# One-hots of eight steps by one VectorE operation, register tables as 16-bit rows, and a third chunk at the opening of layer 4

## The chip, the cores and the metric

The kernel runs on one core of a Trainium2 chip. Its time is the device time in microseconds (us) of one execution, and the figure of the kernel before is the median of three runs. The engines named below are TensorE (PE in the profile, with its weight loads as PEld), VectorE (DVE), ScalarE (ACT), GpSimd (POOL) and SyncE (SP, which here starts most transfers and releases the steps of the first stage). A name with q behind it, such as SPq or PEldq, is the engine's own queue of instructions that are not arithmetic.

## The reference

The input is a graph of 3125 nodes with 256 features and 50,000 edges, sorted by destination. Destinations are drawn as 3125·u², so that low-numbered nodes have many edges and high-numbered nodes few. Cut to what is computed:

```
deg  = count of edges into each node + 1;  dinv = 1/sqrt(deg)
conv(h, W, b) = dinv * (A + I) (dinv * (h W)) + b
h  = relu(conv(x, W1, b1));  h = relu(conv(h, W2, b2));  h = conv(h, W3, b3)
x1 = layernorm(x + h)
n  = x1 W_neigh, each row keeping only its 32 largest values
y  = layernorm(x1 + x1 W_self + (A n) / max(deg - 1, 1))
```

A[d, s] counts the edges from s to d. The three convolutions are called layers 1 to 3 here, and the last aggregation, A n, layer 4.

## The kernel before, in words

**Stage 1 makes A in SBUF from the edge list, by counting.** Nodes are cut into 158 windows of 20 destinations and 25 tiles of 125 sources. The edges are cut into 391 groups of 128, one edge to a partition. A step is a pair of a window and a group that meet, and there are 548 of them (NSTEP). For each step one matmul adds to a bank of PSUM: its weights are `lohot`, a 128x128 one-hot of the source's place in its tile (125 columns, and three more columns for sums), and its moving operand is `keyhot`, a 128x500 one-hot of source tile and place in the window. Both are rings of 8 (RING), so VectorE may be at most eight steps ahead of TensorE (semaphore `s_cnt` counts finished steps). VectorE makes every `keyhot` (L744) and the even steps' `lohot` (L742), and GpSimd the odd steps' `lohot` (L520), each by one comparison of a row of numbers with a per-partition scalar.

TensorE takes the bank of each step from a register. It loads registers for 32 steps (LOADS) at a time from the table `bank_at`, 32-bit integers in a tile of its own, at L1045; this is one TENSOR_LOAD on its own queue, ahead of the step's matmul. The steps are in addition released four at a time by SP (`s_go`), which loads from the 16-bit table `gate_at` how many windows must be free (L385, released at L390). ScalarE copies two windows at a time out of PSUM to A (L583, 79 of them), clears their banks (L588) and frees them; the number of steps that it has to wait for comes from the 16-bit table `ends_at` (L578). Both 16-bit tables lie in the tile `DG`: `gate_at` begins where `DG` begins, and `ends_at` 552 bytes further on. Eight banks hold eight windows, so TensorE can be four pairs of windows ahead of ScalarE. When the last pair is out, ScalarE moves the rows of sums by DMA (L594), and TensorE begins layer 1.

**Layers 1 to 4** each run over seven chunks of target tiles (`chunk(i)`: tiles 1-4, tile 0, 5-8, 9-12, and so on; two chunks alternate in a loop after the first three) and within each over seven groups of source tiles (`aggregate`, `agg_group`, L1077 for layers 1 and 2, L1087 for 3 and 4). Between two groups TensorE does the next part of other chunks, which the function `between(q)` chooses. In layer 3 the work between groups is the normalisation's transposes (`transpose_x1`, L1187), the product with the weights of self and neighbour (`self_and_neighbour`, L1199), and then VectorE finds the 32 largest of each row (L981, L987, in four rounds), ScalarE and GpSimd write the sparse rows in two parts (L661, L556), and these are the operand of layer 4.

**The opening of layer 4.** Its groups 0 to 5 are ready before its last one, since group 6 is the sparse rows of the last chunk, which are only being made. So TensorE first aggregates chunk 0 and chunk 1 over groups 0 to 5 (with the last chunk's transposes put after group 1 of chunk 0, and its products after groups 2 and 3), waits for the last sparse rows, and then does group 6 of both, which begins with the subtraction of the tile's own rows (L1110). Chunk 2 follows after them, over all groups at once, two tiles at a time. Chunks alternate between PSUM banks 0-1 and 2-3 for aggregation; banks 4 and 5 take the transposes, 6 and 7 the products. VectorE takes each pair of tiles out (L916), computes mean and variance (L923, L928), GpSimd the reciprocal root (L532, L534), VectorE scales (L910) and SP stores (L473) and loads the next chunk's residual (L431).

Of the kernel before, what the change touches and what calls it, by code (L numbers as in the profile page):

```python
# [50 lines left out]
NS = PIECES * PS  # L51
BANKS = 8
RING = 8
GATE = 4
LOADS = 32
NOWHERE = 32000
# [26 lines left out]
def groups_of(p):  # L83

    return range(max(0, p * PS - NW + 1) // 128, min(GK - 1, ((p + 1) * PS - 1) // 128) + 1)


def chunk(i):
# [28 lines left out]
def gnn(nc, x, src, dst, w1, b1, w2, b2, w3, b3, wself, wneigh, out):  # L117
    def sb(name, shape, dt):
        return nc.alloc_sbuf_tensor(name, shape, dt).ap()
# [14 lines left out]
    S = SX[:, 0:XS0].bitcast(F32)  # L134
    X = SX[:, XS0:XS0 + NT * 2 * D]
    Xf = SX[:, XS0:].bitcast(F32).rearrange("p (t d) -> p t d", d=D)
    W = sb("W", [128, HB, 2 * D], F32)
    W3 = sb("W3", [128, HB, D], F32)
    W1p = sb("W1p", [128, HB, 2, D], F16)
    sums = sb("sums", [3 * NT, N], F16)  # L140
    DG = sb("DG", [128, CT * TR], F32)
    B12 = sb("B12", [128, 2, D], F32)
# [7 lines left out]
    deg, dinv, sdeg, rdeg, rneigh = (tabs[0:TR, i, :] for i in range(5))  # L150
    rdeg1 = tabs[0:TR, 6, :]
    mhalf = tabs[0:TR, 5, :]
    bank_at = sb("bank_at", [1, NS], I32)
    lohot = sb("lohot", [128, RING, 128], F16)
    stats = sb("stats", [128, CT, 6], F32)
    mv = sb("mv", [128, CT, 2], F32)
    rstd = sb("rstd", [128, CT], F32)
# [18 lines left out]
    o += RING * KEYS  # L176
    iota_key = S.bitcast(F16)[:, o:o + KEYS]
    o += KEYS
    iota_lo = S.bitcast(F16)[:, o:o + 126]
    o += 126  # L180
    steptab = SX[:, o:o + 4 * NS].bitcast(F32).rearrange("p (q s) -> p q s", q=2)
    o += 4 * NS
    assert o <= XS0, o
    NGATE = NS // GATE
    gate_at = DG[0:1, 0:NGATE].bitcast(U16)[:, 0:NGATE]
    ends_at = DG[0:1, NGATE:NGATE + NW // 2].bitcast(U16)[:, 0:NW // 2]


    o = 0
# [40 lines left out]
    s_tlo = sem("step_lo_columns_ready")  # L230
    s_tab = sem("step_tables_ready")
    s_hots = sem("step_one_hots_ready")
    s_plo = sem("pool_lo_one_hots_ready")
    s_go = sem("steps_may_go")
    s_cnt = sem("step_counted")
    s_free = sem("window_banks_free")
# [111 lines left out]
    with nc.Block() as block:  # L348
# [133 lines left out]
        def _(pool):  # L482
            done = [0]

            def link(ins):
# [18 lines left out]
            pool.sem_inc(s_pc, 1)  # L504
            link(pool.iota(iota_key, pattern=[[1, KEYS]], base=1, channel_multiplier=0,
                           allow_small_or_imprecise_dtypes=True))
            link(pool.iota(iota_lo, pattern=[[1, 126]], base=0, channel_multiplier=0,
                           allow_small_or_imprecise_dtypes=True))

            link(pool.memset(lohot[:, :, TR:128], 0.0))  # L510
            for c, (p0, p1) in enumerate(((0, 32), (32, 64), (64, 128))):
                link(pool.memset(lohot[p0:p1, :, TR + c:TR + c + 1], 1.0))
            pool.sem_inc(s_pc, 1)

            for s in range(1, NSTEP, 2):
                if s % PS == 1:
                    pool.wait_ge(s_tlo, s // PS + 1)
                if s >= RING:
                    pool.wait_ge(s_cnt, s - RING + 1)
                pool.tensor_scalar(lohot[:, s % RING, 0:TR], iota_lo[:, 0:TR], steptab[:, 1, s:s + 1], None,  # L520
                                   ALU.is_equal).then_inc(s_plo, 1)

            for n, (a, b) in enumerate(POWERS):
                pool.wait_ge(s_degc, 1 if b <= SUMS[3] else 2)
# [40 lines left out]
        def _(act):  # L565
            for p in range(PIECES):
                act.wait_ge(s_places, p + 1)
                act.activation(steptab[:, 1, p * PS:(p + 1) * PS], P[:, KB[p], PS:2 * PS], ACT.Copy
                               ).then_inc(s_tlo, 1)


# [106 lines left out]
        def _(dve):  # L678
# [58 lines left out]
            def hots(s):  # L737

                if s >= RING:
                    dve.wait_ge(s_cnt, s - RING + 1)  # L740
                if s % 2 == 0:
                    dve.tensor_scalar(lohot[:, s % RING, 0:TR], iota_lo[:, 0:TR], steptab[:, 1, s:s + 1], None,  # L742
                                      ALU.is_equal)
                dve.tensor_scalar(keyhot[:, s % RING, :], iota_key, steptab[:, 0, s:s + 1], None,  # L744
                                  ALU.is_equal).then_inc(s_hots, 1)

            dve.wait_ge(s_pc, 2)
            for p in range(PIECES):
                dve.wait_ge(s_places, p + 1)
                dve.tensor_tensor(tmpk[:, piece(p)], P[:, WB[p], 0:PS], iota_s[:, piece(p)], ALU.is_equal)  # L750
                link(dve.scalar_tensor_tensor(nb[0:1, piece(p)], P[0:1, WB[p], PS:2 * PS], float(BANK),
                                              iota512[0:1, piece(p)], ALU.mult, ALU.subtract))
                dve.tensor_scalar(fl[0:1, piece(p)], nb[0:1, piece(p)], BANK * (BANKS - 1) / 2, TURN, ALU.add, ALU.add)
                dve.wait_ge(s_tlo, p + 1)
                link(dve.scalar_tensor_tensor(steptab[:, 0, piece(p)], P[:, KB[p], 0:PS], 1.0, tmpk[:, piece(p)],
                                              ALU.add, ALU.mult))
                dve.scalar_tensor_tensor(bank_at[0:1, piece(p)], fl[0:1, piece(p)], TURN, nb[0:1, piece(p)],
                                         ALU.subtract, ALU.subtract).then_inc(s_tab, 1)
                if p < PIECES - 1:
                    for s in range(p * RING // 2, (p + 1) * RING // 2):  # L760
                        hots(s)
# [234 lines left out]
            def layer4(i, k):  # L996
                def ready(h):

                    if k < 2:
                        dve.wait_ge(s_used, 3 * NC * NC + 2 * NC - 1 + k)  # L1000
                    else:
                        dve.wait_ge(s_used, 3 * NC * NC + 2 * NC * (i - 1) + NC * (h + 1))

                dve.wait_ge(s_xr[k % 2], len(ROWS) * (16 * (4 - k % 2) + 8 * (i + 2 - k % 2)))
                normalise(i, k, PAIRS + pairs_before(i), 2 * ((3 * NC + k) % 2), rneigh, ready, k >= 2)

            chunks(dve, layer4)

# [1 line left out]
        def _(pe):  # L1010
# [31 lines left out]
            for s in range(NSTEP):  # L1042
                if s % LOADS == 0:
                    n = min(LOADS, NSTEP - s)
                    _, bank = nc.values_load_multi_w_load_instructions(  # L1045
                        bank_at[0:1, s:s + n], engines=[mybir.EngineType.PE], min_val=0, max_val=BANK * (BANKS - 1),
                        skip_runtime_bounds_check_because="banks are numbered modulo BANKS")
                if s % GATE == 0:
                    pe.wait_ge(s_go, s // GATE + 1)
                pe.wait_ge(s_hots, s + 1)  # L1050
                if s % 2:
                    pe.wait_ge(s_plo, s // 2 + 1)
                pe.matmul(Pf[:, bass.ds(bank[s % LOADS], KEYS)], lohot[:, s % RING, :], keyhot[:, s % RING, :],  # L1053
                          start=False, stop=True, skip_group_check=True).then_inc(s_cnt, 1)


# [7 lines left out]
                    last.then_inc(s_dcol, 1)  # L1064
            pe.wait_ge(s_loops, 1)

            def agg_group(k, l, t0, tiles, tile, n, first, final):

                nt = tiles[1]
                for u in range(n):  # L1070
                    t = tile + u
                    if l < 2:
# [7 lines left out]
                    else:  # L1080
                        for j in range(*tiles):
                            lhs = AT[0:TR, bass.ds(t * AC + (t0 + j) * TR, TR)]
                            for a in range(2):
                                rhs = X[0:TR, bass.ds(t * 2 * D + a * D, D)]


                                last = pe.matmul(P[0:TR, 2 * (k % 2) + j // 2, (j % 2) * D:(j % 2 + 1) * D],  # L1087
                                                 lhs, rhs, start=first and u == 0 and a == 0 and j % 2 == 0,
                                                 stop=final and u == n - 1 and a == 1
                                                 and (j % 2 == 1 or j == nt - 1))  # L1090
                return last

            def aggregate(i, k, l, between, groups=range(NC), tiles=None):
# [4 lines left out]
                for q in groups:  # L1098
# [7 lines left out]
                    if l == 3 and q == NC - 1:  # L1106

                        for j in range(*tiles):
                            for a in range(2):
                                pe.matmul(P[0:TR, 2 * (kk % 2) + j // 2, (j % 2) * D:(j % 2 + 1) * D],  # L1110
                                          minus16[0:TR, :], X[0:TR, bass.ds((t0 + j) * 2 * D + a * D, D)],
                                          start=False, stop=False)
                    last = agg_group(kk, l, t0, tiles, 0 if q == 0 else 4 * q - 3, 1 if q == 0 else CT,
# [120 lines left out]
            def layer4(i, k):  # L1234
                if k == 0:

                    pe.wait_ge(s_aev, pairs_before(NC - 1))
                    aggregate(0, 0, 3, lambda q: tile_work(NC - 1, 4, q, 1), range(NC - 1))
                    pe.wait_ge(s_aev, PAIRS)
                    aggregate(1, 1, 3, lambda q: None, range(NC - 1))  # L1240
                    aggregate(0, 0, 3, lambda q: None, [NC - 1])
                    aggregate(1, 1, 3, lambda q: None, [NC - 1])
                elif k > 1:

                    for h, tiles in enumerate(pairs(CT)):
                        pe.wait_ge(s_aev, PAIRS + (h + 1 if k == 2 else pairs_before(i - 1)))
                        aggregate(i, k, 3, lambda q: None, tiles=tiles)

            chunks(pe, lambda i, k: layer12(i, k, 0))
# [23 lines left out]
```

## Time and profile before

| | us |
|---|---|
| median of 3 runs (929.37 to 930.28) | 929.83 |
| the profiled execution | 929.7 |
| its span, first to last instruction | 927.9 |
| TensorE busy | 819.3 (88%) |
| VectorE busy | 487.2 (53%) |
| GpSimd busy | 275.5 (30%) |
| ScalarE busy | 216.0 (23%) |
| mean granted TensorE clock | 0.958 of full |

TensorE is busy nearly all of the time from 271 us on, and about two thirds of it before. The shares of busy time are means over stages that have different limits; the rows below are of the two stages that the change touches: the counting steps (31 to 267 us) and the passage from layer 3 to layer 4 (760 to 820 us).

### The profile page before, as it was taken

The page shows a single profiled execution, that of the slowest core. Times are in us where ns is not written, and L with a number is a line of the kernel's source. Part 1 is how long each engine was busy: PE and PEld are TensorE (multiplying, and loading weights), DVE is VectorE, ACT ScalarE, POOL GpSimd, SP SyncE. Part 2 cuts the span into 40 slices and gives each one's busy share as a digit, 9 for nine tenths or more (in the row PEclk, how much of TensorE's full clock was granted, in tenths as well). Part 3 has the DMA queues.
Part 4 walks back from the last instruction along what each step waited for, and adds up shares of the span by engine and source line. Part 5 has one row for each costly group of instructions (what it writes and reads, how often), then busy time and mean ns, then how long its engine had stood idle before and what let it go on. Part 6 is the DMA issues. An engine that isn't in the chain of part 4 may idle for free.

```text
span 927.9 us, 16212 instructions
## 1 busy us (share of the span) xinstructions
PE 819.3 (88%) x5180; PEld 542.0 (58%) x5180; DVE 487.2 (53%) x1650; ACT 216.0 (23%) x315; POOL 275.5 (30%) x377
## 2 busy tenths in 40 slices
PE   3577777657669999999999999999999998999997
PEld 1222222222225654555565555798899987999996
DVE  7699999879774222212221122236778666622222
ACT  0025567789781010111000000001111111000000
POOL 2599999879750000000000000021321121110000
PEclk9989888889679999999999999999999999999999
DMA  7100000000000100014010002311222143131110
GB/s 181 26 1 1 1 1 1 10 1 6 4 26 1 28 1 23 22 50 111 1 28 1 23 23 72 89 28 45 63 65 57 36 110 101 41 83 50 51 45 22
DMA packets 38034, 35.49 MB, mean 38 GB/s; under 512 B 3856, under 2 KB 37900, under 8 KB 37975
## 3 DMA queue, kind: packets, MB, share of 16 engines
q1 hardware_dynamic: 37615, 34.25, 14.1%
q10 hardware_dynamic: 360, 0.47, 0.4%
q8 instruction: 35, 0.57, 0.3%
q14 instruction: 24, 0.20, 0.1%
HBM read 19.77 MB, written 14.46 MB: 37 GB/s over the span
## 4 chain that ended last, share of the span: by engine, by line
PE 61%; DVE 18%; ACT 10%; issue 5%; SPq 2%; ACTq 2%; POOL 1%; DVEq 1%; DMA 0%; POOLq 0%
PE P L1077 29%; PE P L1087 21%; DVE SX L744 9%; ACT AT L583 4%; ACT P L588 4%; PE P L1149 4%; DVE lohot L742 3%; PE P L1053 3%; PE P L1199 2%; PE P L1132 2%; SPq L385 1%; DVE SX L987 1%; DVE B L981 1%; ACTq L578 1%; POOL SX L556 1%
## 5 line engine op out<-in xcount | busy, mean ns | idle before, releaser
L1087 PE MATMUL P<-SX,AT 125*125 125x256 f16 x2500 | 280.3, 274 | 0.0
L1087 PEld LDWEIGHTS P<-SX,AT 125*125 (+1 forms) x2500 | 275.7, 137 | 1.5 <-DVE SX L916 0.2
L1077 PE MATMUL P<-AT,SX 125*128 (+2 forms) x1400 | 272.4, 354 | 0.0
L1053 PE MATMUL P<-SX,lohot 128*128 128x500 f16 x548 | 168.4, 438 | 71.6 <-DVE SX L744 41.1
L520 POOL TENSOR_SCALAR lohot<-SX 128x125 f16<-128x125 f16 x274 | 211.6, 788 | 45.9 <-PE P L1053 33.4
L1077 PEld LDWEIGHTS P<-AT,SX 125*128 125x128 f16 x1400 | 128.4, 98 | 136.9 <-issue 3.2
L744 DVE TENSOR_SCALAR SX<-SX 128x500 f16<-128x500 f16 x548 | 184.6, 377 | 0.0
L1053 PEld LDWEIGHTS P<-SX,lohot 128*128 128x128 f16 x548 | 59.6, 109 | 180.1 <-issue 158.5
L540 POOL TENSOR_TENSOR SX<-SX,B 125x1024 f32<-125x1024 f32 (+1 forms) x7 | 14.8, 2117 | 354.5 <-DMA SX<-in_x 354.5
L583 ACT ACTIVATE AT<-P 128x1000 f16<-128x1000 f32 x79 | 78.2, 994 | 90.1 <-PE P L1053 90.0
L848 DVE SCALAR_TENSOR_TENSOR SX<-P,tabs,SX 125x256 f16<-125x256 f32 (+1 forms) x50 | 20.9, 478 | 129.4 <-ACT SX L620 129.4
L742 DVE TENSOR_SCALAR lohot<-SX 128x125 f16<-128x125 f16 x274 | 74.3, 271 | 23.9 <-PE P L1053 21.7
L588 ACT ACTIVATE P<-zero 128x1000 f32<-128x1000 f32 x75 | 75.5, 1007 | 7.2 <-ACT AT L583 0.4
L620 ACT ACTIVATE SX<-P,tabs 125x256 f16<-125x256 f32 (+1 forms) x50 | 19.8, 474 | 242.2 <-PE P L1149 242.2
L916 DVE SCALAR_TENSOR_TENSOR SX<-P,tabs,SX 125x256 f32<-125x256 f32 x50 | 21.9, 476 | 84.6 <-PE P L1087 79.8
L858 DVE TENSOR_SCALAR SX<-P 128x1000 f16<-128x1000 f32 (+1 forms) x14 | 15.2, 1089 | 68.8 <-PE P L1077 42.1
L556 POOL TENSOR_TENSOR SX<-SX 125x256 f16<-125x256 f32 x25 | 16.2, 669 | 113.4 <-ACT SX L661 113.4
L532 POOL TENSOR_SCALAR rstd<-mv 125x2 f32<-125x2 f32 (+1 forms) x26 | 5.8, 221 | 126.1 <-DVE mv L928 126.1
L981 DVE MAX8 B<-SX 125x8 f32<-125x256 f32 x100 | 37.5, 415 | 9.7 <-ACT SX L646 9.3
L987 DVE MATCH_REPLACE8 SX<-B,SX 125x256 f32<-125x256 f32 x100 | 40.2, 410 | 0.2 <-issue 0.2
L1199 PE MATMUL P<-W,DG 128*125 128x512 f16 x150 | 34.6, 379 | 1.0 <-DVE DG L957 1.0
L867 DVE TENSOR_TENSOR SX<-P,SX 128x1000 f16<-128x1000 f32 (+1 forms) x7 | 7.6, 1087 | 51.2 <-ACT SX L611 51.2
(117 smaller groups left out, 390.2 us busy)
## 6 DMA issues: line engine op xcount, KB each, us to landing
SX<-xparts SPq DMA_DIRECT2D x15, 448.0 KB
SX<-in_x SPq DMA_DIRECT2D x12, 448.0 KB
xparts<-SX SPq DMA_DIRECT2D x10, 448.0 KB
base<-SX SPq DMA_DIRECT2D x25, 112.0 KB
SX<-base SPq DMA_DIRECT2D x6, 448.0 KB
out<-SX SPq DMA_DIRECT2D x12, 224.0 KB
xparts<-SX SPq DMA_DIRECT2D x23, 112.0 KB
SX<-xparts SPq DMA_DIRECT2D x15, 52.0 KB
```

The costliest lines, as they stand in the source:

```text
L520: pool.tensor_scalar(lohot[:, s % RING, 0:TR], iota_lo[:, 0:TR], steptab[:, 1, s:s + 1], None, ALU.is_equal).then_inc(s_plo, 1)
L583: act.activation(ATt[:, :, 2 * WIN * j:2 * WIN * (j + 1)].rearrange("p t (b c) -> p b t c", b=2), P[:, b:b + 2, 0:KEYS].rearrange("p b (t ...
L588: act.activation(P[:, b:b + 2, 0:KEYS], zero32[:, :].unsqueeze(2).broadcast_to([128, 2, KEYS]), ACT.Copy).then_inc(s_free, 2)
L742: dve.tensor_scalar(lohot[:, s % RING, 0:TR], iota_lo[:, 0:TR], steptab[:, 1, s:s + 1], None, ALU.is_equal)
L744: dve.tensor_scalar(keyhot[:, s % RING, :], iota_key, steptab[:, 0, s:s + 1], None, ALU.is_equal).then_inc(s_hots, 1)
L981: dve.max(top8[0:TR, v, r, :], row).then_inc(s_topk, 1)
L987: dve.match_replace(neigh_left[v], top8[0:TR, v, r, :], row, GONE).then_inc(s_topk, 1)
L1053: pe.matmul(Pf[:, bass.ds(bank[s % LOADS], KEYS)], lohot[:, s % RING, :], keyhot[:, s % RING, :], start=False, stop=True, skip_group_check ...
L1077: last = pe.matmul(P[:, 2 * (k % 2) + h, 0:nt * TR], lhs, rhs, start=first and u == 0 and a == 0, stop=final and u == n - 1 and a == 1)
L1087: last = pe.matmul(P[0:TR, 2 * (k % 2) + j // 2, (j % 2) * D:(j % 2 + 1) * D], lhs, rhs, start=first and u == 0 and a == 0 and j % 2 == 0, ...
L1149: last = pe.matmul(P[0:TR, 6 + j // 2, (j % 2) * D:(j % 2 + 1) * D], hT[:, a, kt, j * TR:(j + 1) * TR], w, start=kt == 0 and (a, b) == PRO ...
L1199: last = pe.matmul(P[0:TR, 6 + slot2(k, j), :], x1T[:, slot2(k, j), a, h, :], W4p[h][b], start=h == 0 and (a, b) == PRODUCTS[0], stop=h == ...
```

## The change

1. **One-hots.** `lohot` becomes a ring of two blocks (LORING), each of 128 columns by 8 steps (LOS), with the eight steps of one column side by side (16 bytes). VectorE fills the 125 columns of a block by one `tensor_tensor` comparison of 1000 elements: the column numbers, each repeated eight times, with the eight steps' values, broadcast over columns. It does this ahead of every eighth step's `keyhot`. GpSimd's loop is gone, and so is the even steps' `tensor_scalar`. The matmul's weights are now read with eight elements from column to column. The column values `steplo` are 16-bit. `W1p`, used only after the steps, lies in the same memory as `lohot`.
2. **Register tables.** `bank_at`, `gate_at` and `ends_at` lie in one tile `rows` of 16-bit numbers, each beginning at a multiple of 16 bytes. `bank_at` was of 32 bits before.
3. **Opening of layer 4.** Chunk 2 joins chunks 0 and 1: its groups 0 to 5 are aggregated, into banks 4 and 5, before the wait for the last sparse rows, and its group 6 after theirs. The last chunk's transposes and products come one group later (after groups 2, 3 and 4).

```diff
+LOS = 8
+LORING = 2
...
+    rows = sb("rows", [1, rows16(NS) + rows16(NS // GATE) + rows16(NW // 2)], U16)
-    bank_at = sb("bank_at", [1, NS], I32)
-    lohot = sb("lohot", [128, RING, 128], F16)
+    lohot = sb("lohot", [128, LORING, 128, LOS], F16)
...
-    gate_at = DG[0:1, 0:NGATE].bitcast(U16)[:, 0:NGATE]
-    ends_at = DG[0:1, NGATE:NGATE + NW // 2].bitcast(U16)[:, 0:NW // 2]
+    bank_at = rows[:, 0:NS]
+    gate_at = rows[:, rows16(NS):rows16(NS) + NGATE]
+    ends_at = rows[:, rows16(NS) + rows16(NGATE):rows16(NS) + rows16(NGATE) + NW // 2]
...
-            for s in range(1, NSTEP, 2):
-                if s % PS == 1:
-                    pool.wait_ge(s_tlo, s // PS + 1)
-                if s >= RING:
-                    pool.wait_ge(s_cnt, s - RING + 1)
-                pool.tensor_scalar(lohot[:, s % RING, 0:TR], iota_lo[:, 0:TR], steptab[:, 1, s:s + 1], None,
-                                   ALU.is_equal).then_inc(s_plo, 1)
...
-                if s % 2 == 0:
-                    dve.tensor_scalar(lohot[:, s % RING, 0:TR], iota_lo[:, 0:TR], steptab[:, 1, s:s + 1], None,
-                                      ALU.is_equal)
+                if s % LOS == 0:
+                    dve.tensor_tensor(lohot[:, s // LOS % LORING, 0:TR, :], iota_lo,
+                                      steplo[:, s:s + LOS].unsqueeze(1).broadcast_to([128, TR, LOS]),
+                                      ALU.is_equal).then_inc(s_los, 1)
...
-                    aggregate(0, 0, 3, lambda q: tile_work(NC - 1, 4, q, 1), range(NC - 1))
+                    aggregate(0, 0, 3, lambda q: tile_work(NC - 1, 4, q, 2), range(NC - 1))
                     pe.wait_ge(s_aev, PAIRS)
                     aggregate(1, 1, 3, lambda q: None, range(NC - 1))
+                    for tiles in pairs(CT):
+                        aggregate(2, 2, 3, lambda q: None, range(NC - 1), tiles)
                     aggregate(0, 0, 3, lambda q: None, [NC - 1])
                     aggregate(1, 1, 3, lambda q: None, [NC - 1])
-                elif k > 1:
+                    for tiles in pairs(CT):
+                        aggregate(2, 2, 3, lambda q: None, [NC - 1], tiles)
+                elif k > 2:
```

## Rows read from the trace of the kernel before

**Rows 1.** Busy time by stretch: start:end, length, busy (instructions) of each engine, clock, DMA.
```profile
core 0: us, PE busy (x) PEld busy (x) DVE busy (x) ACT busy (x) POOL busy (x), PEclk, DMA share, GB/s
31.20:44.50 13.30, 9.84 (x32) 3.54 (x32) 12.48 (x48) 0.00 (x0) 11.93 (x16) 1.00 0.00 1
...
147.90:161.00 13.10, 9.93 (x33) 3.45 (x33) 12.73 (x49) 9.75 (x10) 12.35 (x17) 0.89 0.01 2
```

**Rows 2.** Chain of waits, one DVE cycle of four steps: start, us, what.
```profile
111.20 0.20 DVE lohot L742
111.39 0.49 DVE SX L744 x2
111.88 0.20 DVE lohot L742
112.08 0.70 DVE SX L744 x2
112.77 0.20 DVE lohot L742
```

**Rows 3.** Timeline of VectorE before the steps, GpSimd idle: start, us, line, operation.
```profile
21.12 0.24 DVE L742 TENSOR_SCALAR lohot<-SX 128x125 f16<-128x125 f16 x1
21.28 0.59 DVE L744 TENSOR_SCALAR SX<-SX 128x500 f16<-128x500 f16 x2
21.80 0.24 DVE L742 TENSOR_SCALAR lohot<-SX 128x125 f16<-128x125 f16 x1
```

**Rows 4.** Groups of 16-bit and 32-bit tensor_tensor on VectorE: busy, mean ns.
```profile
L780 DVE TENSOR_TENSOR AT<-AT,ident 125x3000 f16<-125x3000 f16 x1 | 1.7, 1749 | 1.0 <-ACT AT L583 1.0
L729 DVE TENSOR_TENSOR AT<-AT 128x368 f16<-128x368 f16 x1 | 0.4, 351 | 0.0
L867 DVE TENSOR_TENSOR SX<-P,SX 128x1000 f16<-128x1000 f32 x6 | 7.2, 1199 | 51.2 <-ACT SX L611 51.2
```

**Rows 5.** Register loads by line: ns min/median/max, first and last start.
```profile
L1045 PEldq TENSOR_LOAD <-bank_at x18: 333/2130/2324, 24.5 to 262.4; - x18
L385 SPq TENSOR_LOAD <-DG x5: 2055/6454/6651, 24.4 to 245.7; - x5
L578 ACTq TENSOR_LOAD <-DG x3: 3356/6686/6881, 24.4 to 236.1; - x3
```

**Rows 6.** Steps on TensorE after an idle: one row of the chain, then timeline rows.
```profile
31.25 3.11 PE P L1053 x7
...
34.55 1.66 PEld L1053 LDWEIGHTS P<-SX,lohot 128*128 128x128 f16 x8 [0.26 <-issue]
...
57.37 1.96 PE L1053 MATMUL P<-SX,lohot 128*128 128x500 f16 x7 [2.06 <-DVE SX L744]
...
263.79 1.03 PE L1053 MATMUL P<-SX,lohot 128*128 128x500 f16 x4 [0.99 <-SPq L390]
```

**Rows 7.** Groups of weight loads on TensorE, by shape.
```profile
L1077 PEld LDWEIGHTS P<-AT,SX 125*128 125x128 f16 x1400 | 128.4, 98 | 136.9 <-issue 3.2 <-DVE SX L789 0.3
L1187 PEld LDWEIGHTS P<-ident,SX 125*128 125x128 f32 x50 | 5.7, 141 | 7.7 <-DVE SX L910 3.6 <-issue 2.7
```

**Rows 8.** Chain of waits on ScalarE, one pair of windows, and its end.
```profile
151.44 0.96 ACT AT L583
152.48 1.01 ACT P L588
153.49 0.93 ACT AT L583
...
263.62 3.61 ACT AT L583 x4
```

**Rows 9.** Timeline of TensorE from layer 3 to layer 4.
```profile
759.17 11.52 PE L1087 MATMUL P<-SX,AT 125*125 125x256 f16 x104
774.07 0.76 PE L1187 MATMUL P<-ident,SX 125*128 125x125 f32 x4 [3.38 <-DVE SX L910]
774.67 5.32 PE L1087 MATMUL P<-SX,AT 125*125 125x256 f16 x32
...
782.85 3.66 PE L1087 MATMUL P<-SX,AT 125*125 125x256 f16 x32
...
801.65 1.06 PE L1110 MATMUL P<-SX,minus 125*125 125x256 f16 x8 [0.98 <-POOL SX L556]
```

**Rows 10.** Timeline of VectorE, first pairs of tiles of chunks 0 and 1.
```profile
806.32 0.88 DVE L916 SCALAR_TENSOR_TENSOR SX<-P,tabs,SX 125x256 f32<-125x256 f32 x2 [6.50 <-PE P L1087]
...
812.12 0.48 DVE L916 SCALAR_TENSOR_TENSOR SX<-P,tabs,SX 125x256 f32<-125x256 f32 x1
```

More of the change, by code:

```diff
@@ L85, in groups_of, with rows16 @@
     return range(max(0, p * PS - NW + 1) // 128, min(GK - 1, ((p + 1) * PS - 1) // 128) + 1)
+def rows16(n):
+    return -(-n // 8) * 8
 def chunk(i):
@@ L136, in gnn @@
     Xf = SX[:, XS0:].bitcast(F32).rearrange("p (t d) -> p t d", d=D)
+    rows = sb("rows", [1, rows16(NS) + rows16(NS // GATE) + rows16(NW // 2)], U16)
     W = sb("W", [128, HB, 2 * D], F32)
     W3 = sb("W3", [128, HB, D], F32)
-    W1p = sb("W1p", [128, HB, 2, D], F16)
     sums = sb("sums", [3 * NT, N], F16)
@@ L152, in gnn @@
     mhalf = tabs[0:TR, 5, :]
-    bank_at = sb("bank_at", [1, NS], I32)
-    lohot = sb("lohot", [128, RING, 128], F16)
+    lohot = sb("lohot", [128, LORING, 128, LOS], F16)
+    W1p = lohot.rearrange("p r c s -> p (r c s)")[:, 0:HB * 2 * D].rearrange("p (h a d) -> p h a d", h=HB, a=2)
     stats = sb("stats", [128, CT, 6], F32)
@@ L178, in gnn @@
     o += KEYS
[L179 to L182, printed above, removed]
+    iota_lo = S.bitcast(F16)[:, o:o + TR * LOS].rearrange("p (c s) -> p c s", s=LOS)
+    o += TR * LOS
+    steplo = SX[:, o:o + NS]
+    o += NS
+    stepkey = SX[:, o:o + 2 * NS].bitcast(F32)
+    o += 2 * NS
     assert o <= XS0, o
     NGATE = NS // GATE
-    gate_at = DG[0:1, 0:NGATE].bitcast(U16)[:, 0:NGATE]
-    ends_at = DG[0:1, NGATE:NGATE + NW // 2].bitcast(U16)[:, 0:NW // 2]
+    bank_at = rows[:, 0:NS]
+    gate_at = rows[:, rows16(NS):rows16(NS) + NGATE]
+    ends_at = rows[:, rows16(NS) + rows16(NGATE):rows16(NS) + rows16(NGATE) + NW // 2]
     o = 0
@@ L232, in gnn @@
     s_hots = sem("step_one_hots_ready")
-    s_plo = sem("pool_lo_one_hots_ready")
+    s_los = sem("step_lo_one_hots_ready")
     s_go = sem("steps_may_go")
@@ L506, in _ @@
                            allow_small_or_imprecise_dtypes=True))
-            link(pool.iota(iota_lo, pattern=[[1, 126]], base=0, channel_multiplier=0,
+            link(pool.iota(iota_lo, pattern=[[1, TR], [0, LOS]], base=0, channel_multiplier=0,
                            allow_small_or_imprecise_dtypes=True))
-            link(pool.memset(lohot[:, :, TR:128], 0.0))
+            link(pool.memset(lohot[:, :, TR:128, :], 0.0))
             for c, (p0, p1) in enumerate(((0, 32), (32, 64), (64, 128))):
-                link(pool.memset(lohot[p0:p1, :, TR + c:TR + c + 1], 1.0))
+                link(pool.memset(lohot[p0:p1, :, TR + c:TR + c + 1, :], 1.0))
             pool.sem_inc(s_pc, 1)
-            for s in range(1, NSTEP, 2):
-                if s % PS == 1:
-                    pool.wait_ge(s_tlo, s // PS + 1)
-                if s >= RING:
-                    pool.wait_ge(s_cnt, s - RING + 1)
-                pool.tensor_scalar(lohot[:, s % RING, 0:TR], iota_lo[:, 0:TR], steptab[:, 1, s:s + 1], None,
-                                   ALU.is_equal).then_inc(s_plo, 1)
             for n, (a, b) in enumerate(POWERS):
@@ L567, in _ @@
                 act.wait_ge(s_places, p + 1)
-                act.activation(steptab[:, 1, p * PS:(p + 1) * PS], P[:, KB[p], PS:2 * PS], ACT.Copy
+                act.activation(steplo[:, p * PS:(p + 1) * PS], P[:, KB[p], PS:2 * PS], ACT.Copy
                                ).then_inc(s_tlo, 1)
@@ L740, in hots @@
                     dve.wait_ge(s_cnt, s - RING + 1)
-                if s % 2 == 0:
-                    dve.tensor_scalar(lohot[:, s % RING, 0:TR], iota_lo[:, 0:TR], steptab[:, 1, s:s + 1], None,
-                                      ALU.is_equal)
-                dve.tensor_scalar(keyhot[:, s % RING, :], iota_key, steptab[:, 0, s:s + 1], None,
+                if s % LOS == 0:
+                    dve.tensor_tensor(lohot[:, s // LOS % LORING, 0:TR, :], iota_lo,
+                                      steplo[:, s:s + LOS].unsqueeze(1).broadcast_to([128, TR, LOS]),
+                                      ALU.is_equal).then_inc(s_los, 1)
+                dve.tensor_scalar(keyhot[:, s % RING, :], iota_key, stepkey[:, s:s + 1], None,
                                   ALU.is_equal).then_inc(s_hots, 1)
@@ L754, in _ @@
                 dve.wait_ge(s_tlo, p + 1)
-                link(dve.scalar_tensor_tensor(steptab[:, 0, piece(p)], P[:, KB[p], 0:PS], 1.0, tmpk[:, piece(p)],
+                link(dve.scalar_tensor_tensor(stepkey[:, piece(p)], P[:, KB[p], 0:PS], 1.0, tmpk[:, piece(p)],
                                               ALU.add, ALU.mult))
@@ L997, in ready @@
                 def ready(h):
-                    if k < 2:
-                        dve.wait_ge(s_used, 3 * NC * NC + 2 * NC - 1 + k)
+                    if k < 3:
+                        dve.wait_ge(s_used, 3 * NC * NC + 4 * (NC - 1) + 1 + k + h * (k == 2))
                     else:
@@ L1004, in layer4 @@
                 dve.wait_ge(s_xr[k % 2], len(ROWS) * (16 * (4 - k % 2) + 8 * (i + 2 - k % 2)))
-                normalise(i, k, PAIRS + pairs_before(i), 2 * ((3 * NC + k) % 2), rneigh, ready, k >= 2)
+                normalise(i, k, PAIRS + pairs_before(i), 4 if k == 2 else 2 * ((3 * NC + k) % 2), rneigh, ready, k >= 2)
             chunks(dve, layer4)
@@ L1050, in _ @@
                 pe.wait_ge(s_hots, s + 1)
-                if s % 2:
-                    pe.wait_ge(s_plo, s // 2 + 1)
-                pe.matmul(Pf[:, bass.ds(bank[s % LOADS], KEYS)], lohot[:, s % RING, :], keyhot[:, s % RING, :],
+                if s % LOS == 0:
+                    pe.wait_ge(s_los, s // LOS + 1)
+                pe.matmul(Pf[:, bass.ds(bank[s % LOADS], KEYS)], lohot[:, s // LOS % LORING, :, s % LOS], keyhot[:, s % RING, :],
                           start=False, stop=True, skip_group_check=True).then_inc(s_cnt, 1)
@@ L1065, in _, with bank_of @@
             pe.wait_ge(s_loops, 1)
+            def bank_of(k, l):
+                return 4 if l == 3 and k == 3 * NC + 2 else 2 * (k % 2)
             def agg_group(k, l, t0, tiles, tile, n, first, final):
                 nt = tiles[1]
+                bank = bank_of(k, l)
                 for u in range(n):
@@ L1084, in agg_group @@
                                 rhs = X[0:TR, bass.ds(t * 2 * D + a * D, D)]
-                                last = pe.matmul(P[0:TR, 2 * (k % 2) + j // 2, (j % 2) * D:(j % 2 + 1) * D],
+                                last = pe.matmul(P[0:TR, bank + j // 2, (j % 2) * D:(j % 2 + 1) * D],
                                                  lhs, rhs, start=first and u == 0 and a == 0 and j % 2 == 0,
@@ L1109, in aggregate @@
                             for a in range(2):
-                                pe.matmul(P[0:TR, 2 * (kk % 2) + j // 2, (j % 2) * D:(j % 2 + 1) * D],
+                                pe.matmul(P[0:TR, bank_of(kk, l) + j // 2, (j % 2) * D:(j % 2 + 1) * D],
                                           minus16[0:TR, :], X[0:TR, bass.ds((t0 + j) * 2 * D + a * D, D)],
@@ L1237, in layer4 @@
                     pe.wait_ge(s_aev, pairs_before(NC - 1))
-                    aggregate(0, 0, 3, lambda q: tile_work(NC - 1, 4, q, 1), range(NC - 1))
+                    aggregate(0, 0, 3, lambda q: tile_work(NC - 1, 4, q, 2), range(NC - 1))
                     pe.wait_ge(s_aev, PAIRS)
                     aggregate(1, 1, 3, lambda q: None, range(NC - 1))
+                    for tiles in pairs(CT):
+                        aggregate(2, 2, 3, lambda q: None, range(NC - 1), tiles)
                     aggregate(0, 0, 3, lambda q: None, [NC - 1])
                     aggregate(1, 1, 3, lambda q: None, [NC - 1])
-                elif k > 1:
-                    for h, tiles in enumerate(pairs(CT)):
-                        pe.wait_ge(s_aev, PAIRS + (h + 1 if k == 2 else pairs_before(i - 1)))
+                    for tiles in pairs(CT):
+                        aggregate(2, 2, 3, lambda q: None, [NC - 1], tiles)
+                elif k > 2:
+                    for tiles in pairs(CT):
+                        pe.wait_ge(s_aev, PAIRS + pairs_before(i - 1))
                         aggregate(i, k, 3, lambda q: None, tiles=tiles)
```

## The prediction

> **What bounds the kernel now.** I read the page's busy shares first. They say TensorE, at 88%, but TensorE is continuous only from 271 us on, so I cut the time before into blocks of 32 steps, which is how often TensorE loads registers, and read the busy times of each block [rows 1]. A block takes about 13 us. In the first one VectorE is busy for 12.48 us, GpSimd for 11.93 and TensorE for 9.84: TensorE is not the limit of the steps. The ten blocks from 31.2 to 161.0 us average 12.98 us. Then I read the chain of waits in one of them: it runs on VectorE alone, in a pattern of four steps that takes 112.77 - 111.20 = 1.57 us, 0.393 us a step [rows 2]. The comparison L744 takes 0.25 us of the chain in one pair and 0.35 us in the next, while before the steps, with GpSimd idle, a pair of steps takes 21.80 - 21.12 = 0.68 us, 0.34 a step [rows 3]. So VectorE and GpSimd hold each other up. Later ScalarE takes over: a pair of windows costs it 153.49 - 151.44 = 2.05 us [rows 8], and 79 pairs make about 160 us, with 10 us for its two later register loads besides [rows 5]. Third, the register loads [rows 5]: TensorE's takes 2.13 us for 32 values, and SP's and ScalarE's take 6.45 and 6.69 us for the same number. Last, the passage from layer 3 to 4, where TensorE stands for 3.38 and 0.98 us [rows 9].
>
> **Part 1, the one-hots.** Removed: 274 operations L742 and GpSimd's 274 L520. Added: 69 tensor_tensor of 1000 elements. A comparison L744 without GpSimd costs (0.68 - 0.16)/2 = 0.26 us of VectorE, where 0.16 is the distance from the start of L742 to that of L744 [rows 3]. The added operation is not in the trace. Two f16 tensor_tensor rows, one with an operand repeated over an outer dimension, take 1749 ns for 3000 elements and 351 for 368, a slope of 0.53 ns an element; the row whose input is f32 in PSUM takes 1199 ns for 1000 [rows 4]. So 1000 elements take 0.35 + 632 · 0.53 = 0.69 us at the one end and 1.20 at the other. All operands are f16 in SBUF and have the innermost step of one, so I take 0.69, less the 0.08 us by which VectorE's next operation starts before the end of the last (0.24 long, 0.16 apart, [rows 3]): 0.61. Eight steps cost 8 · 0.26 + 0.61 = 2.69 us, 0.337 a step (0.40 at the other end). With two blocks of `lohot` the operation waits for the same count of steps as the `keyhot` behind it, so it adds no wait. What the ring hides of TensorE's load is 8 · 0.337 = 2.7 us.
>
> The weights are now 16 bytes apart from column to column. No such load is in the trace; loads take 98 ns in f16 and 141 in f32 [rows 7]. At the low end nothing changes. At the high end the stretch from column to column acts like bytes: 2 more bytes a column cost 43 ns, and 14 more, seven times that, make 98 + 301 = 399 ns. Up to 208 ns it would lie beside the matmul ahead (8 steps in 1.66 us, [rows 6]). I take nothing. The Trainium skill (SBUF — State Buffer, "Door 1", the note on 16-byte lines) speaks against this edit: accesses that each go to another line of 16 bytes pay a penalty, and here each column is a line of its own. No row here shows its size.
>
> **Part 2, the register tables, which decides.** `bank_at` becomes a table of 16 bits. Its 32-bit load takes 2.13 us for 32 values and 0.333 for the last 4, which is 64 ns a value. SP's 16-bit load takes 6.45 us for 32 and 2.06 for the last 10 of the 138 gates, 200 ns a value. ScalarE's takes 6.69 and, for 15, 3.36: 196 ns [rows 5]. Two explanations fit: the type, or the engine. The rows have no 16-bit load on TensorE, so its price lies between 2.1 and 6.45 us (a load that takes less than 2.1 gains nothing, as the ring already hides it). That it is the starting address doesn't fit: `gate_at` begins where a tile begins and is slow, and `ends_at`, 552 bytes on, costs only 0.23 us more. I take 6.45, since two rows of this type on two engines agree within 4% and one row of the other type is three times faster. The Trainium skill (Runtime: NRT & Kernel Launch, "Instruction fetch mechanics") states some 200 ns a register for such loads, even many at once. The 16-bit rows agree, the 32-bit row at 64 ns does not; by the rule the type would not matter and the time would be that of the first rival, by the rows it decides.
>
> What is queued behind the load: TensorE's steps, and behind them VectorE (full ring) and ScalarE. A block then goes so. TensorE resumes with eight steps ready. After its 6.5 us idle at the start the first 7 steps took 3.11 us, 0.444 each, that is at half clock, and then 0.208 each [rows 6]; the idle here is as long. VectorE replaces those 7 as they are used. The remaining 32 - 8 - 7 = 17 are made at 0.337, 5.7 us. Then the load, 6.45, and 0.15 for the last matmul and the wait. Sum 3.11 + 5.7 + 6.6 = 15.4 us a block. Seventeen blocks from 31.2 end at 31.2 + 262 = 293, less 5.6, as the seventeenth load has 4 values: the last steps begin at 287.5 to 288.5. Before, the last four began at 263.8 [rows 6], so the stage ends 24.5 us later. ScalarE's 170 us lie within that and no longer count, nor does the chain's tail of four copies [rows 8]. The first load runs beside SP's, 6.65 us, and costs nothing.
>
> **Part 3, layer 4.** TensorE's matmul work is the same. With the transposes one group later, group 2's 32 matmuls fill the 3.38 us in which it waited for L910, and the half clock that followed goes: 32 matmuls took 5.32 us there and take 3.66 elsewhere [rows 9], 1.7 us. The sparse rows then come about 1.7 us earlier, and chunk 2's 168 matmuls at 0.109 (18 us) stand ahead of the wait for them, so the 0.98 us goes too. Sum 6.1. Late next is VectorE: chunk 3 writes the bank of chunk 1, whose copy comes 812.12 - 806.32 = 5.8 us after chunk 0's [rows 10], and 0.5 for itself, while TensorE now has only group 6 of chunks 1 and 2 to do in between, 10 + 40 matmuls, 5.5 us. That is a new wait of 0.9 us. Net gain 5.2; bounds 1 and 6.1. After it TensorE runs without a gap to the end, so this is the kernel's.
>
> **Sum.** 929.7 + 24.5 - 5.2 = 949.0. The profiled execution's 929.7 is 0.1 under the median of the runs, so the forecast is 949.
>
> **Rivals.**
> - *Loads stay fast on TensorE* (it is the engine, not the type). For it: the three rows differ in both. Against: ScalarE and SP agree so closely. A block is then 32 · 0.337 = 10.8, and up to 0.5 for a stretch at half clock after the 2 us idle. The first ten blocks gain 12.98 - 11.3 each, 17 us, but near pair 28 ScalarE's line binds, so I take 15.5. Time 929.7 - 15.5 - 5.2 = 909, faster.
> - *Loads fast, but the one-hots or the strided weights at their high end.* A step is 0.40 us, a block 13, as before; only layer 4's gain is left: 920 to 931.
> - *Loads slow, and the clock stays low.* With TensorE idle for 6.5 of 15 us, half clock (twice 0.208) could last the block: 32 · 0.417 + 6.6 = 19.9 us, times 17. This ends at about 1020. For it: some blocks already have a mean clock of 0.89 [rows 1]. Against: full rate came back after 3.1 us at the start.
> - A part of the same kind, smaller: loads slow and one-hots at 1.2 us, 17 steps · 0.06 a block, 966.
>
> **Chances.** Loads slow as forecast 0.58, fast 0.28, fast with a slow step 0.06, slow with low clock or slow one-hots 0.08. The forecast's own range, with no or two stretches of half clock a block and layer 4's bounds, is 940 to 963. The range to hold 8 in 10 has to reach the first rival: 906 to 962. This kernel can be told from no change at about 0.2%, 1.9 us. Faster 0.33, same 0.02, slower 0.65.
>
> **What would show it.** TENSOR_LOAD on TensorE's queue: 6.4 us or 2.1. Distance of L1053's blocks: 15.4 us (11.3 if fast). The tensor_tensor at about 690 ns; L744 without its long form; weight loads still near 100 ns; no GpSimd in the stage. In the passage to layer 4 no idle ahead of L1187 and of the first L1110, and one of about 1 us ahead of chunk 3. The forecast is wrong if the 16-bit load takes 2 us on TensorE.

## The result, and the profile after

The changed kernel takes 987.2 us (median of 4 runs, 985.8 to 988.4), the kernel before 930.1 us beside it. The ratio is 1.061, with a 95% interval of 1.059 to 1.063. The direction was forecast, the size was not: 949 was named, in a range from 906 to 962. The profiled execution has a span of 984.0 us, against 927.9.

The two views that say most are the register loads by line and TensorE's timeline over one block of 32 steps. The columns are those of [rows 5] and [rows 6].

```profile
L1051 PEldq TENSOR_LOAD <-rows x18: 986/7522/9012, 24.4 to 321.1; - x18
L398 SPq TENSOR_LOAD <-rows x5: 2053/6457/6648, 24.4 to 303.0; - x5
L583 ACTq TENSOR_LOAD <-rows x3: 3358/6709/6890, 24.4 to 293.3; - x3
...
100.73 7.04 PE L1059 MATMUL P<-SX,lohot 128*128 128x500 f16 x24 [7.38 <-issue]
108.28 2.15 PE L1059 MATMUL P<-SX,lohot 128*128 128x500 f16 x8 [0.51 <-DVE SX L750]
117.81 0.64 PE L1059 MATMUL P<-SX,lohot 128*128 128x500 f16 x1 [7.38 <-issue]
```

TensorE's load of 32 values went from 2.13 us [rows 5] to 7.52, and between this block and the next TensorE does nothing for 7.38 us; ahead of the other blocks of 32 it is 7.1 to 8.9 us. "issue" is what the profile calls time in which an engine waits for no other; here it is the engine's own queue, held by the load: one starts at 110.03 us and ends at 117.55, and the next step starts at 117.81. The loads of SP and ScalarE took what they took before. The chain of waits over the block ahead of it (start, us, what), and the busy time of a block:

```profile
83.67 3.15 PE P L1059 x7
86.81 0.02 issue
86.84 0.63 DVE SX L750 x2
87.46 0.59 DVE lohot L747
88.05 2.08 DVE SX L750 x8
...
93.38 2.09 DVE SX L750 x8
95.47 5.26 issue
...
core 0: us, PE busy (x) PEld busy (x) DVE busy (x) ACT busy (x) POOL busy (x), PEclk, DMA share, GB/s
100.70:117.80 17.10, 9.19 (x32) 4.73 (x32) 11.00 (x36) 6.04 (x6) 0.00 (x0) 0.80 0.00 0
203.10:311.20 108.10, 57.13 (x192) 28.53 (x192) 66.88 (x216) 74.31 (x76) 0.00 (x0) 0.77 0.04 4
```

VectorE does its share of a block in 11.00 us, faster than the 12.48 of [rows 1], and waits for six. GpSimd is out of the stage. The waits name the same thing from the other side, and the groups give the new prices. Of the 17.8 us under SP's release (L403), 14.7 are two idles in which the load of TensorE ran as well, ahead of the first step (7.6) and of the step at 311.22 us (7.1); only 3.1 us are waits for a bank alone.

```profile
DVE lohot L747 <- PE P L1059: 107.8, 18, 8.7
...
PE P L1059 <- SPq L403: 17.8, 6, 7.6
...
L747 DVE TENSOR_TENSOR lohot<-SX 128x1000 f16<-128x1000 f16 x69 | 46.7, 677 | 108.0 <-PE P L1059 107.8
L1059 PEld LDWEIGHTS P<-SX,lohot 128*128 128x128 f16 x548 | 81.1, 149 | 217.6 <-issue 193.3
```

The steps' last copy began at 325.1 us; before, it began at 266.2. So the stage costs 58.9 us more. Layers 1 and 2 are unchanged (319.5 us in both traces). Layer 3 took 2.3 us more and layer 4 5.2 less: 58.9 + 2.3 - 5.2 = 56.0, within rounding the 56.1 by which the spans differ.

### The profile page after: what moved, and what is told of

Read it like the earlier page. It is cut to its first block, busy times and chain, and to the rows that moved or that the text cites. A ratio compares the mean times of both kernels' runs of the same rounds, so it can differ in the third digit from the quotient of the medians.

```text
span 984.0 us, 15457 instructions
## 1 busy us (share of the span) xinstructions
PE 810.6 (82%) x5180; PEld 563.6 (57%) x5180; DVE 457.1 (46%) x1445; ACT 216.3 (22%) x315; POOL 65.4 (7%) x103
## 4 chain that ended last, share of the span: by engine, by line
PE 64%; ACT 10%; DVE 10%; issue 9%; SPq 3%; DMA 1%; POOL 1%; ACTq 1%; DVEq 0%; POOLq 0%
PE P L1088 27%; PE P L1098 23%; ACT AT L588 5%; PE P L1059 5%; ACT P L593 5%; DVE SX L750 4%; PE P L1160 3%; SPq L398 3%; PE P L1210 3%; PE P L1143 2%; DVE lohot L747 1%; PE P L1198 1%; DVE SX L922 1%; DVE SX L993 1%; DVE B L987 1%
## 5 line engine op out<-in xcount | busy, mean ns | idle before, releaser
L1059 PE MATMUL P<-SX,lohot 128*128 128x500 f16 x548 | 159.9, 448 | 139.2 <-issue 111.9
L1059 PEld LDWEIGHTS P<-SX,lohot 128*128 128x128 f16 x548 | 81.1, 149 | 217.6 <-issue 193.3
L750 DVE TENSOR_SCALAR SX<-SX 128x500 f16<-128x500 f16 x548 | 152.9, 347 | 2.9 <-PE P L1059 0.3
L747 DVE TENSOR_TENSOR lohot<-SX 128x1000 f16<-128x1000 f16 x69 | 46.7, 677 | 108.0 <-PE P L1059 107.8
L545 POOL TENSOR_TENSOR SX<-SX,B 125x1024 f32<-125x1024 f32 (+1 forms) x7 | 14.8, 2116 | 355.1 <-DMA SX<-in_x 355.1
L666 ACT ACTIVATE SX<-SX 125x256 f16<-125x256 f32 (+1 forms) x25 | 9.6, 417 | 83.9 <-DVE SX L997 83.9
L916 DVE TENSOR_SCALAR SX<-SX,mv,rstd 125x256 f32<-125x256 f32 x50 | 18.7, 414 | 18.6 <-POOL rstd L539 18.6
L530 POOL TENSOR_TENSOR tabs<-tabs 125x3 f32<-125x3 f32 (+1 forms) x3 | 5.2, 1756 | 320.0 <-DVE tabs L781 318.7
```

The source lines that it names most:

```text
L747: dve.tensor_tensor(lohot[:, s // LOS % LORING, 0:TR, :], iota_lo, steplo[:, s:s + LOS].unsqueeze(1).broadcast_to([128, TR, LOS]), ALU.is_ ...
L750: dve.tensor_scalar(keyhot[:, s % RING, :], iota_key, stepkey[:, s:s + 1], None, ALU.is_equal).then_inc(s_hots, 1)
```

## The experiments

All are compared with the kernel before on the same chip. Theory A is that the type of the table sets the price of a load.

**e1, the table of banks in 32 bits.**

```diff
-    rows = sb("rows", [1, rows16(NS) + rows16(NS // GATE) + rows16(NW // 2)], U16)
-    bank_at = rows[:, 0:NS]
+    rows32 = sb("rows", [1, NS + (rows16(NS // GATE) + rows16(NW // 2)) // 2 + 4], I32)
+    rows = rows32[:, NS:].bitcast(U16)
+    bank_at = rows32[:, 0:NS]
```

> The changed kernel with bank_at as a 32-bit table, at a 16-byte boundary of the same tile; the two tables of 16 bits stay. Theory A (the type sets the price): TensorE's load falls from 7.5 to 2.1 us, blocks of 32 steps take 11 to 11.5 us until ScalarE binds, and the time is 905 to 914. Rival B (the strided weights, the shared tile or TensorE itself set it): the loads stay at 7.5 us and the time at 987.

Measured: 912.7 us, ratio 0.978 (0.973 to 0.983). The load took 2.13 us again and blocks 11.1 us:

```profile
L1052 PEldq TENSOR_LOAD <-rows x18: 332/2130/2329, 23.9 to 247.5; - x18
...
core 0: us, PE busy (x) PEld busy (x) DVE busy (x) ACT busy (x) POOL busy (x), PEclk, DMA share, GB/s
87.90:99.00 11.10, 9.15 (x32) 4.74 (x32) 10.75 (x37) 8.05 (x8) 0.00 (x0) 0.85 0.01 1
```

One declaration is worth 75 us. The strided weights are in this kernel too, so rival B falls.

**e2, the one-hots alone** (e1 with the opening of layer 4 as before; the tables lie where they lie in e1).

> As e1, and with the opening of layer 4 as before: the one-hots alone. Theory A: 5 us more than e1, 910 to 919. If the gain of layer 4 is less than its own steps say, the distance to e1 is 1 to 3 us.

Measured: 919.4 us, ratio 0.987 (0.982 to 0.993), just past the 919 that was the upper end of what was expected. The last copy of the steps begins at 251.4 us against 266.2: the one-hots save 14.8 us of the stage. In e1 and e2 layers 1 and 2 took 2.5 us more than in the kernel before (322.0 against 319.5), with half clock until 266 us, 15 us past the end of the steps; before, it lasted 11 us past it. So some of the gain is given back there. Why the clock came back later was not followed up.

**e3, the 16-bit table alone**, in the kernel before.

```diff
-    bank_at = sb("bank_at", [1, NS], I32)
+    bank_at = sb("bank_at", [1, NS], U16)
```

> The kernel before, with bank_at as a 16-bit table in its own tile and nothing else. Theory A: the load takes 7.5 us, a block 0.67 + 24 x 0.393 + 8.0 = 18.1 us, the time 1000 to 1012, slower than the changed kernel. Rival B (the shared tile or the strided weights make it slow): the load stays at 2.1 us and the time at 930. If the engine's load costs 200 ns a value as on SP, 6.4 us a load and about 985.

Measured: 1014.7 us, ratio 1.087 (1.082 to 1.093), a little past what was expected. It has a tile of its own, weights side by side and GpSimd in the loop, and the load takes what it takes in the changed kernel:

```profile
L1045 PEldq TENSOR_LOAD <-bank_at x18: 982/7521/8827, 24.8 to 344.6; - x18
...
core 0: us, PE busy (x) PEld busy (x) DVE busy (x) ACT busy (x) POOL busy (x), PEclk, DMA share, GB/s
88.40:107.20 18.80, 10.28 (x33) 3.70 (x33) 12.63 (x48) 6.03 (x6) 12.41 (x16) 0.77 0.00 1
```

**e4, the opening of layer 4 alone.**

> The kernel before with the new opening of layer 4 alone. By the steps of the prediction 5.2 us less, 924.7. Rival: the wait for residuals in layer 3, which was 2.5 us longer in the trace of the changed kernel, belongs to this part: then 927.

Measured: 925.4 us, ratio 0.993 (0.990 to 0.995). From layer 3 on this trace is 5.2 us shorter than before (324.3 against 329.5), and the longer wait in layer 3 is not in it. Over all traces, layers 3 and 4 took 324.3 to 327.0 us with the new opening and 329.5 to 330.5 with the old; layer 4 by itself is 5.2 us shorter in this trace, as in that of the changed kernel. Where the changed kernel lost its 2.3 us, in layer 3, a store of `base` took 1.82 us to issue instead of 0.79 and the residual behind it came later. The traces of e6, e7 and e9 lost 2.0 to 2.7 us in layer 3 too; those of e1, e4, e5 and e8 lost 1.0 us at most. All seven have the new opening, so the opening alone does not bring the loss. What does is not shown.

**e5, all three tables in 32 bits.**

```diff
-    rows = sb("rows", [1, rows16(NS) + rows16(NS // GATE) + rows16(NW // 2)], U16)
+    rows = sb("rows", [1, rows16(NS) + rows16(NS // GATE) + rows16(NW // 2)], I32)
...
-                    sp.wait_ge(s_free, free[j])
+                    sp.wait_ge(s_free, free[j] & 255)
...
-                act.wait_ge(s_cnt, ends[j % LOADS])
+                act.wait_ge(s_cnt, ends[j % LOADS] & 1023)
```

The masks leave the values as they are. They are in e6 and e8 too, where the loads are slow, so they are not what makes a load fast.

> As e1, and the tables of SP and ScalarE as 32-bit ones too (each value masked by a register operation before the wait). Theory A (the type, on every engine): SP's load falls from 6.45 to 2.1 us and ScalarE's from 6.7 to 2.1. SP's first load stands on the path, 4.4 us; ScalarE's second and third and SP's fourth lie in the part that ScalarE binds, up to 4.6 + 2.3 + 4.4. Time 897 to 904. Rival C (32-bit loads are fast on TensorE alone): the loads stay at 6.4 us and the time at 912.

Measured: 898.3 us, ratio 0.964 (0.962 to 0.967), the best of all and 89 us under the changed kernel. The type works alike on all three engines, so rival C falls:

```profile
L1051 PEldq TENSOR_LOAD <-rows x18: 337/2130/2320, 23.9 to 233.5; - x18
L398 SPq TENSOR_LOAD <-rows x5: 959/1864/2058, 23.9 to 217.0; - x5
L583 ACTq TENSOR_LOAD <-rows x3: 1627/1978/2174, 23.9 to 209.0; - x3
```

The first step starts at 26.6 us instead of 30.7 in e1, since SP's first load stood on the path. The last copy of the steps begins at 237.6 us instead of 251.5, so the other 10 us of the 14 are gained later in the stage.

**e6 and e8, the same tables off their 16-byte rows.** In e6 each begins 4 bytes past one, in e8 8 bytes.

```diff
-    bank_at = rows[:, 0:NS]
+    bank_at = rows[:, 1:1 + NS]
```

> As e5, with all three tables begun 4 bytes past a 16-byte boundary. Theory A: the loads take what they take in e5, within 0.3 us. Rival D (16-byte rows are what makes a 32-bit load fast): the loads take 200 ns a value or more, and the time is 985 or more.

> As e6, with the tables begun 8 bytes past a 16-byte boundary instead of 4. If the fast load needs 16-byte rows: 7.5 us on TensorE and about 985. If 8 bytes are enough: 2.1 us and about 898.

Measured: 985.7 and 983.5 us (one run each). This is where theory A, as it stood, fell: type alone does not set the price. The loads of e6, then of e8:

```profile
L1051 PEldq TENSOR_LOAD <-rows x18: 997/7537/8862, 23.9 to 321.4; - x18
L398 SPq TENSOR_LOAD <-rows x5: 2067/6472/6665, 23.9 to 303.2; - x5
L583 ACTq TENSOR_LOAD <-rows x3: 3415/6815/7051, 23.9 to 293.4; - x3
```

```profile
L1051 PEldq TENSOR_LOAD <-rows x18: 997/7537/8867, 23.8 to 320.9; - x18
```

In these runs a load was fast only with both, 32-bit values and a start at a multiple of 16 bytes (offsets of 4 and 8 bytes were tried, 12 was not). The short loads hint at what it does. In e5 SP's 32 values take 1.86 us and its last 10 take 0.96. Eight groups of four would be 0.23 us each; two groups (0.46) and two single values at the slow 0.2 (0.4) make most of the 0.96. ScalarE's 15, three groups (0.74) and three singles (0.63), would take 1.37 and take 1.63, where all singles take 3.36. So the rows fit, roughly, a load of four values at a time, with the rest one by one. That is an estimate from the lengths at hand and was not tried at others.

**e7, GpSimd kept busy.** As e1, with GpSimd's 274 comparisons written to memory that nobody reads.

> As e1, and GpSimd makes its 274 comparisons of 125 columns as in the kernel before, but into memory that nobody reads. If the sharing between VectorE and GpSimd was the limit of the steps, a block takes 12.5 us again instead of 11.1 and the time is 920 to 926. If only the number of VectorE's operations counts, it stays at 912.

Measured: 924.9 us, ratio 0.993 (0.990 to 0.996). Each of eight comparisons now takes 0.32 us of the chain instead of 0.26:

```profile
core 0: us, PE busy (x) PEld busy (x) DVE busy (x) ACT busy (x) POOL busy (x), PEclk, DMA share, GB/s
94.60:107.30 12.70, 9.97 (x32) 4.70 (x33) 12.59 (x37) 7.96 (x8) 11.82 (x16) 0.88 0.01 2
...
108.49 2.59 DVE SX L764 x8
111.07 0.59 DVE lohot L761
```

So the 12 us come back with GpSimd's work alone: e7 is as fast as e4, which has the old one-hots (925.4 us). Beside a busy GpSimd the merged operation saves next to nothing. But it is also what lets GpSimd fall silent. With single comparisons VectorE alone would need 0.68 us for two steps and 0.16 for the odd step's `lohot` [rows 3], 0.42 us a step; shared with GpSimd it was 0.393, and merged, with GpSimd silent, it is 0.334 (2.67 for eight). That 0.42 is an estimate from rows, and no run has it.

**e9, the steps of a block apart.** As e5, with the 128 columns of a step side by side: the same one operation, written with 256 bytes from element to element.

```diff
-    lohot = sb("lohot", [128, LORING, 128, LOS], F16)
+    lohot = sb("lohot", [128, LORING, LOS, 128], F16)
```

> As e5, with lohot laid out step by step again (128 columns of a step side by side), so that the one operation of VectorE writes with 256 bytes from element to element and the weights are read side by side. The operation should lose the rate of 0.53 ns an element and take 1.1 to 1.25 us instead of 0.68, the weight load 96 ns instead of 144; a block of 32 steps then takes 13.2 us instead of 11.1, and the time is 905 to 915. If the layout makes no difference to VectorE, 898.

Measured: 1130.2 us, ratio 1.214 (1.210 to 1.219). The expectation had the direction and missed the size by far:

```profile
L747 DVE TENSOR_TENSOR lohot<-SX x69: 4572/4633/4699, 17.8 to 461.4; 128x1000 f16<-128x1000 f16 x69
```

4.63 us instead of 0.68. In this order of elements, with the eight steps innermost, the merged operation pays only if they lie side by side. An operation that goes through the columns innermost, and so would write side by side in this layout, was not tried.

## Why the prediction was right and where it failed

*VectorE's and GpSimd's sharing and the one-hots: right.* The merged operation was put at 0.69 us and took 0.677. The cycle of eight steps was put at 2.69 and is 2.67 in the chain. e1's blocks are 11.1 us against 10.8 to 11.3. The stage gained 14.8 us in e2; the first rival had 15.5.

*The strided weights: right to count nothing, for the reason given.* These are the steps' weight loads before and after, ns min/median/max:

```profile
L1053 PEld LDWEIGHTS P<-SX,lohot x548: 95/96/152, 31.2 to 264.3; 128*128 128x128 f16 x183
...
L1059 PEld LDWEIGHTS P<-SX,lohot x548: 140/144/171, 32.4 to 323.2; 128*128 128x128 f16 x183
```

A load went from 96 ns to 144 (mean 149), inside the 208 ns of a matmul. The Trainium skill (SBUF — State Buffer, "Door 1") has accesses that each reach another 16-byte line pay a penalty. The row agrees: there is one, 50% on the weights, and it is hidden.

*The price of TensorE's load: the step that failed.* The prediction took 6.45 us from SP's and ScalarE's rows, as the upper end. It was 7.52, with 986 ns for 4 values, 233 ns a value against SP's 200. The upper end of an unmeasured cost was another engine's price, without any margin, and it was multiplied by sixteen blocks: 1.07 us each, 17 us. This is the largest of the terms that were wrong, and about half of the miss.

*The block's other terms: too small by 0.6 us, 10 us in all.* VectorE's 24 steps took 9.05 us after TensorE's return and not 8.84, and the load begins 0.25 us after the last comparison and is followed by 0.26 us, where 0.15 was set down for all. The half clock after the idle was as forecast, 7 steps in 3.15 us.

*"ScalarE's 170 us lie within that": wrong, 6 us.* From 203 to 311 us six blocks took 18.0 us each and not 17.07. TensorE can be only four pairs of windows ahead, and where it has that lead it waits for the bank between steps and then for the load too:

```profile
301.04 1.07 PE L1059 MATMUL P<-SX,lohot 128*128 128x500 f16 x4 [0.90 <-SPq L403]
...
303.06 1.07 PE L1059 MATMUL P<-SX,lohot 128*128 128x500 f16 x4 [0.95 <-SPq L403]
```

The steps of this block, from 291.57 us to its load, took 2.6 us more than those of the block from 100.73. Two limits that alternate add up; the sum had only the greater. Of the other 3 us, 1.5 are one load of TensorE that took 9.01 us, for a reason that is not shown, and the rest is spread over the blocks. Outside the six blocks there is TensorE's first load, which at 7.7 us now ends after SP's (1.1 us), and 1 us at the end of the steps, where it again waits for banks. Together 17 + 10 + 6 + 1 + 1 = 35 us, the distance from the forecast 24.5 to 58.9 within rounding.

*Layer 4: right, 5.2 us as forecast in its own stage.* No idle ahead of the transposes or of the first L1121, and this wait, put at 0.9 us, is 1.1:

```profile
886.04 9.16 PE L1098 MATMUL P<-SX,AT 125*125 125x256 f16 x82 [1.12 <-DVE SX L922]
```

*The reasoning on type and address: half right.* That the 16-bit type would cost on TensorE was shown by e1 and e3. "That it is the starting address doesn't fit" is refuted by e6 and e8. Both rows in hand were of 16-bit tables, which are slow at every address in these runs, so they could say nothing about what the address does to a 32-bit one; the fast table of [rows 5] happened to start on a 16-byte row. The sentence of the Trainium skill (Runtime: NRT & Kernel Launch, "Instruction fetch mechanics") that such loads cost some 200 ns a register, many or few, holds here for 16-bit tables and for shifted ones (200 to 235 ns), and not for 32-bit ones on 16-byte rows (58 to 67).

## What to carry to other kernels

Load registers from 32-bit tables that begin on 16-byte rows (multiples of four values should do best, by the estimate above), and read every engine's TENSOR_LOAD rows before a table's type or place is touched: a table can be made three and a half times dearer by a declaration. If a cost has no row, put a margin above the nearest row, above all where it is multiplied by the turns of a loop. Where GpSimd helps VectorE with small operations, count what each takes from the other, and whether VectorE can do the whole with fewer operations: here neither the merged operation beside a busy GpSimd nor, by estimate, VectorE alone with single comparisons gains anything; the two together gained 12 us.

## What the runs showed of the hardware

- A load of 32 registers, median of each kernel's trace: 1.86 us on SP, 1.98 on ScalarE and 2.13 on TensorE for 32-bit values on a 16-byte row; 6.46, 6.71 and 7.52 for 16-bit values; 6.47, 6.82 and 7.54 for 32-bit values 4 bytes off a row, and 7.54 on TensorE 8 bytes off. TensorE's is the dearest.
- A tensor_tensor of 1000 f16 elements takes 0.68 us if it writes them side by side and 4.63 if it writes each 256 bytes from the last.
- Weights of 128 f16 columns 16 bytes apart from column to column load in 144 ns instead of 96.
- With GpSimd silent, a comparison of 500 f16 columns takes 0.26 us of VectorE; beside GpSimd's comparisons 0.32.
